# Eight tiles a turn in TensorE's expert loops, expert outputs added on VectorE alone, and a shorter reciprocal root

### What is the reference?

```python
def moe(x):                       # per token: top K of E experts, by router logits
    out = sum(weight[k] * (silu(x @ wg[e[k]]) * (x @ wu[e[k]])) @ wd[e[k]] for k in range(K))
    return out                    # layer 0: plus two shared experts; layer 1: without

x = layernorm(x + self_attention0(x))
x = layernorm(x + cross_attention0(x, ctx))
x = layernorm(x + moe0(x))        # E=64, K=4, hidden 64
x = layernorm(x + self_attention1(x))
x = layernorm(x + cross_attention1(x, ctx))   # with quantised q, k, v, probabilities
x = layernorm(x + moe1(x))        # E=8, K=2, hidden 512
```

### What does the change do?

TensorE's loop over tiles takes eight tiles a turn instead of four (its first eight tiles stand ahead of the loop, as four did), and reads 16 expert numbers at the start of a turn instead of 8. All additions of expert outputs are on VectorE; GpSimd has none, and its semaphore `added` is gone. In the first layer the additions for batches 2 and 3 stand in the first two steps of the next attention's loop, and the steps of the normalisation of tiles 4 to 7 are spread anew over the steps after. In the second layer the four batches are normalised in two halves of four tiles, and the first output DMA waits for the first half. A Newton step has three operations instead of four. The loops of VectorE, ScalarE, GpSimd and SyncE still take four tiles a turn.

```diff
@@ -310,7 +310,7 @@
         shared = ("g_psum", "silu_ready", "hid_ready")
         single = ("mask_ready", "exp_in", "exp_ready", "rank_psum", "e_ready", "e_psum", "routed", "x_ready", "placed")
         per_tile = ("t_psum", "t_ready", "gu_psum", "act_ready", "h_ready", "hT_psum", "hT_ready", "y_psum", "y_copied")
-        moe_sems = {n: sem(f"ffn_{n}") for n in per_batch + shared_batch + shared + single + per_tile + ("x_copied", "row_ready", "added")}
+        moe_sems = {n: sem(f"ffn_{n}") for n in per_batch + shared_batch + shared + single + per_tile + ("x_copied", "row_ready")}
         moe_sems["sent"] = [sem(f"ffn_sent{i}") for i in range(4)]
         moe_sems["loaded"] = [sem(f"ffn_loaded{i}") for i in range(4)]
         moe_sems["stored"] = [sem(f"ffn_stored{i}") for i in range(4)]
@@ -318,7 +318,7 @@
         FFN0 = Signals(moe_sems)
         FFN1 = FFN0.after({**{n: BATCH for n in per_batch + shared_batch}, **{n: BATCH * SHARED_HIDDEN // 128 for n in shared},
                            **{n: 1 for n in single}, "x_ready": 3, **{n: MOE0.tiles for n in per_tile},
-                           "x_copied": 2, "added": 3 * MOE0.picks, "row_ready": 1 + 2 * MOE0.picks,
+                           "x_copied": 2,  "row_ready": 1 + 2 * MOE0.picks,
                            "sent": 16 * TILES, "loaded": 16 * MOE0.tiles // 4,
                            "stored": 16 * MOE0.tiles // 4, "fetched": 16})
 
@@ -474,9 +474,9 @@
             tile_traffic(sp, MOE1, FFN1)
             fetch_outputs(MOE1, FFN1)
             rows_out, early = out.rearrange("(i p) d -> p i d", p=128), TILES - 4
+            sp.wait_ge(*FFN1("x_ready", 1))
+            sp.dma_start(rows_out[:, 0:early], x_res[:, 0:early]).then_inc(stored, 16)
             sp.wait_ge(*FFN1("x_ready", 2))
-            sp.dma_start(rows_out[:, 0:early], x_res[:, 0:early]).then_inc(stored, 16)
-            sp.wait_ge(*FFN1("x_ready", 3))
             sp.dma_start(rows_out[:, early:TILES], x_res[:, early:TILES]).then_inc(stored, 16)
             sp.wait_ge(stored, 32)
 
@@ -778,9 +778,9 @@
                         skip_runtime_bounds_check_because="routing clamps them to the experts there are")
                     return v
 
-                def turn(j, u, e_gu, e_d, first=True, second=True, third=True, fourth=True):
+                def turn(j, u, e_gu, e_d, first=True, second=True, third=True, fourth=True, loads=None):
                     if first:
-                        pe.wait_ge(*S("loaded", 16 * (j // 4 + 1) if isinstance(j, int) else j4_loads, u))
+                        pe.wait_ge(*S("loaded", 16 * (j // 4 + 1) if isinstance(j, int) else loads, u))
                         for kc in range(CHUNKS):
                             last = tr(bank[u % 2][:, kc * 128:(kc + 1) * 128], xg[u][:, kc * 128:(kc + 1) * 128], ident)
                         last.then_inc(S["t_psum"], 1)
@@ -815,21 +815,20 @@
                 row_d = 1 if small else 0
                 pe.wait_ge(*S("routed", 1))
                 pe.wait_ge(expert_loaded[moe.stage], 16 * 6)
-                ev, ed = experts(0, 0, 4), experts(row_d, 0, 4)
-                for j in range(4):
-                    turn(j, j, ev[j - 1] if j else None, ed[j - 3] if j == 3 else None,
+                ev, ed = experts(0, 0, 8), experts(row_d, 0, 8)
+                for j in range(8):
+                    turn(j, j % 4, ev[j - 1] if j else None, ed[j - 3] if j >= 3 else None,
                          second=j >= 1, third=j >= 2, fourth=j >= 3)
-                with pe.Fori(1, moe.tiles // 4) as q:
-                    j = q * 4
+                with pe.Fori(1, moe.tiles // 8) as q:
+                    j = q * 8
                     _, e = nc.values_load_multi_w_load_instructions(
-                        turn_experts[0:1].rearrange("p q u -> p (q u)")[:, bass.ds(q * 8, 8)], engines=PEe, min_val=0,
+                        turn_experts[0:1].rearrange("p q u -> p (q u)")[:, bass.ds(q * 16, 16)], engines=PEe, min_val=0,
                         max_val=moe.experts - 1, skip_runtime_bounds_check_because="routing clamps them")
-                    ev = e[0:4]
-                    ed = [nc.s_assert_within(v, 0, (moe.experts - 1) >> row_d, skip_runtime_bounds_check_because=
-                                             "they are halves of those experts") for v in e[4:8]]
-                    j4_loads = j * 4 + 16
-                    for u in range(4):
-                        turn(j + u, u, ev[u], ed[u])
+                    for u in range(8):
+                        at = u // 4 * 8 + u % 4
+                        turn(j + u, u % 4, e[at], nc.s_assert_within(
+                            e[at + 4], 0, (moe.experts - 1) >> row_d,
+                            skip_runtime_bounds_check_because="they are halves of those experts"), loads=j * 4 + 16 * (u // 4 + 1))
                 ev, ed = experts(0, moe.tiles - 1, 1), experts(row_d, moe.tiles - 3, 3)
                 for u in range(3):
                     turn(moe.tiles + u, u, ev[0], ed[u], first=False, second=u == 0, third=u <= 1)
@@ -1530,10 +1529,9 @@
                     step(V.tensor_scalar(bits, v.bitcast(i32), 1, None, ALU.logical_shift_right))
                     step(V.tensor_scalar(y.bitcast(i32), bits, -1.0, RSQRT_SEED, ALU.mult, ALU.add))
                 elif part < 6:
-                    step(V.tensor_tensor(r, y, y, ALU.mult))
+                    step(V.scalar_tensor_tensor(r, y, -0.5, y, ALU.mult, ALU.mult))
                     step(V.tensor_tensor(r, r, v, ALU.mult))
-                    step(V.tensor_scalar(r, r, -0.5, 1.5, ALU.mult, ALU.add))
-                    step(V.tensor_tensor(y, y, r, ALU.mult))
+                    step(V.scalar_tensor_tensor(y, r, 1.5, y, ALU.add, ALU.mult))
                 else:
                     for i in tiles:
                         last = V.tensor_scalar(x_res[:, i, :], y_acc[:, i, :], mean_var[:, i, 0:1], rs_y[:, i:i + 1],
@@ -1558,7 +1556,7 @@
 
             def late_norm(S, stage):
                 dve.wait_ge(*S("y_ready", BATCH))
-                normalise(LATE, Steps(dve, steps["ln"], stage, 17), S["x_ready"])
+                normalise(LATE, Steps(dve, steps["ln"], stage, 14), S["x_ready"])
 
             def add_rows(S, b):
 
@@ -1686,7 +1684,7 @@
 
             def heads(b, more):
                 step = Steps(dve, steps["cross0_heads"], b, 2 * GROUPS)
-                early = Steps(dve, steps["early_ln"], 0, 17)
+                early = Steps(dve, steps["early_ln"], 0, 14)
                 for i in range(GROUPS + 4):
                     if not more:
                         early_norm(S, i + 2, early)
@@ -1827,15 +1825,12 @@
                 for u in range(3):
                     turn(moe.tiles + u, u, second=u == 0, third=u <= 1)
 
-            def add_outputs(S, moe, step):
-
-                dve.wait_ge(*S("fetched", 16, 0))
+            def add_outputs(S, moe, step, b):
+
+                dve.wait_ge(*S("fetched", 16, b))
+                y = y_acc[:, 2 * b:2 * b + 2, :]
                 for k in range(moe.picks):
-                    step(V.tensor_tensor(y_acc[:, 0:2], y_acc[:, 0:2], picks_of(moe, 0)[:, k], ALU.add))
-
-            def norm_of(S, moe, tiles, step):
-                dve.wait_ge(*S("added", moe.picks * (tiles[-1] // 2)))
-                normalise(tiles, step, S["x_ready"])
+                    step(V.tensor_tensor(y, y, picks_of(moe, b)[:, k], ALU.add))
 
             def collect_logits(S, moe):
                 with dve.Fori(0, BATCH) as b:
@@ -1916,9 +1911,9 @@
                 query_blocks(0)
                 value_blocks(0)
 
-            add_outputs(S, MOE0, step)
-            normalise((0, 1), step, S["x_ready"])
-            norm_of(S, MOE0, (2, 3), step)
+            for b in range(2):
+                add_outputs(S, MOE0, step, b)
+                normalise((2 * b, 2 * b + 1), step, S["x_ready"])
             self1_in()
 
             def maxima(k):
@@ -1972,10 +1967,10 @@
                     maxima(k)
                 if k >= 2:
                     normalise_quad(k - 2)
-                if k == 0:
-                    dve.wait_ge(*FFN0("added", 3 * MOE0.picks))
+                if k < 2:
+                    add_outputs(FFN0, MOE0, step, k + 2)
                 if b == 0:
-                    for part in ((0, 1), (2, 3), (4, 5), (6,))[j]:
+                    for part in ((), (0, 1), (2, 3, 4), (5, 6))[j]:
                         norm_part(part, (4, 5, 6, 7), step, FFN0["x_ready"])
                 if j == 1 and b >= 1:
                     step(blocks_T(g_tok, g_ob))
@@ -1999,7 +1994,7 @@
 
             def full_heads(S, b, step, quantised, more):
 
-                early = Steps(dve, steps["early_ln"], 1, 17)
+                early = Steps(dve, steps["early_ln"], 1, 14)
                 for h in range(HEADS + 5):
                     if not more:
                         early_norm(S, h, early)
@@ -2121,10 +2116,10 @@
             route(S, MOE1, step)
```

(21 more changed lines are left out.)

### What did one profiled run look like?

The page is one execution under the profiler, slowest core; times in us unless marked ns, Lnnn a source line. Parts: engine busy times, 40 slices in busy tenths (PEclk is TensorE's granted clock), DMA queues, the critical chain, the costliest instruction groups (busy, mean ns, idle before and its releaser), DMA issues.

```text
span 1088.6 us, 17282 instructions
## 1 busy us (share of the span) xinstructions
PE 793.0 (73%) x4739; PEld 544.5 (50%) x4741; DVE 590.3 (54%) x2112; ACT 467.7 (43%) x1246; POOL 220.0 (20%) x232
## 2 busy tenths in 40 slices
PE   5897677767667888870788874779776634999970
PEld 3665445446555767760555643444443322666640
DVE  4557433545614665656667868667569430323327
ACT  1888443334113444430488770767576421111100
POOL 1210011000473666565000000000000033111122
PEclk9999799767797999995799996695898756999995
DMA  9950190000125555546000001900000002111003
GB/s 299 325 177 2 39 423 2 0 1 1 49 103 166 164 169 165 165 136 221 1 1 2 2 1 60 405 1 0 0 0 1 1 31 85 40 48 46 32 32 112
DMA packets 57860, 95.40 MB, mean 88 GB/s; under 512 B 6993, under 2 KB 49361, under 8 KB 56273
## 3 DMA queue, kind: packets, MB, share of 16 engines
q1 hardware_dynamic: 49200, 71.65, 20.1%
q0 software_dynamic: 8064, 22.08, 5.7%
q10 hardware_dynamic: 544, 1.05, 0.3%
HBM read 55.78 MB, written 38.97 MB: 87 GB/s over the span
## 4 chain that ended last, share of the span: by engine, by line
PE 54%; DVE 16%; ACT 12%; issue 10%; POOL 4%; DMA 3%; SPq 0%; DVEq 0%; ACTq 0%
PE psum L795 12%; PE psum L811 9%; PE psum L508 5%; POOL sorted_x L2199 4%; ACT expert_in L1393 3%; PE psum L1006 3%; PE psum L921 3%; PE psum L785 3%; PE psum L500 3%; PE psum L802 2%; PE psum L933 2%; PE psum L577 2%; PE psum L897 1%; PE psum L492 1%; PE psum L522 1%
## 5 line engine op out<-in xcount | busy, mean ns | idle before, releaser
L2207 POOL DMA_INDIRECT y_rows<-work x120 | 114.9, 958 | 197.7 <-DVE work L1818 182.4
L795 PE MATMUL psum<-expert_in,work 128*128 x576 | 148.8, 389 | 1.1 <-issue 1.1
L1794 DVE CAST work<-work 128x1 f32 (+1 forms) x120 | 18.5, 154 | 188.3 <-ACT work L1298 187.1
L811 PE MATMUL psum<-expert_out,work 128*128 x384 | 108.2, 395 | 1.2 <-DVE work L1818 0.7
L795 PEld LDWEIGHTS psum<-expert_in,work 128*128 128x128 f32 x576 | 87.1, 195 | 37.2 <-issue 36.5
L1290 ACT ACTIVATE work<-work 128x2 f32<-128x2 f32 x120 | 24.4, 203 | 165.3 <-PE psum L785 157.1
L785 PE MATMUL psum<-const,work 128*128 128x128 f32 x240 | 49.0, 287 | 54.4 <-DMA work<-sorted_x 38.2
L2142 POOL TENSOR_TENSOR work<-work,w_region 128x512 f32<-128x512 f32 x8 | 10.1, 1263 | 344.7 <-DVE y_acc L1567 205.4
L1468 ACT ACTIVATE work<-psum,work 128x256 f32<-128x256 f32 x128 | 70.9, 561 | 8.2 <-DVE work L2012 7.6
L811 PEld LDWEIGHTS psum<-expert_out,work 128*128 128x128 f32 x384 | 63.7, 191 | 13.1 <-issue 6.4
L785 PEld LDWEIGHTS psum<-const,work 128*128 128x128 f32 x240 | 32.5, 145 | 74.4 <-DMA work<-sorted_x 39.7
(11 more groups left out here) (247 smaller groups left out, 1628.9 us busy)
## 6 DMA issues: line engine op xcount, KB each, us to landing
expert_in<-in_expert_in SPq DMA_DIRECT2D x8, 2048.0 KB, 14.7
sorted_x<-expert_out SPq DMA_DIRECT2D x15, 1032.0 KB, 13.6
work<-sorted_x SPq DMA_DIRECT2D x120, 129.0 KB
expert_out<-in_expert_out SPq DMA_DIRECT2D x4, 2048.0 KB, 28.0
work<-y_rows SPq DMA_DIRECT2D x4, 1024.0 KB, 9.6
work<-y_rows SPq DMA_DIRECT2D x4, 512.0 KB, 5.4
y_rows<-work POOLq DMA_INDIRECT x120, 2.4
out<-x_res SPq DMA_DIRECT2D x2, 512.0 KB, 2.9
```

The costliest lines, as they stand in the source:

```text
L795: last = mm(dst, xgT[a][:, kc, :], w, start=kc == 0, stop=kc == 1)
L811: last = mm(bank[moe.y_banks[a]][:, 0:DIM], hidT[a][:, n * 128:(n + 1) * 128], w_d[:, bass.ds(e_d, 1), n, :], start=n == 0, stop=n == n_k - 1)
L2207: P.indirect_dma_start(out=y_rows[moe.stage], out_offset=bass.IndirectOffsetOnAxis(ap=y_to[:, j:j + 1], axis=0), in_=y_tile[j % 4], in_off ...
```

### What were the times without the change?

| | us |
|---|---|
| time before, median of 3 runs | 1091.81 (1087.3 to 1095.37) |
| the profiled execution, its own time | 1090.62 |
| its span in the profile | 1088.6 |
| granted TensorE clock, mean | 0.852 of full |

### What was expected?

It took TensorE as the limit of the first expert layer's tile loop, with pauses only between turns. Savings of 5 + 6.5 + 5 + 2 = 18.5 us led from 1091.8 to about 1073.5; it predicted 1074 us, range 1064 to 1084.

### What happened to the run time?

Run time went down by 2.7%.

The kernel after the change takes 1061.71 us, the median of four runs (1054.62, 1056.15, 1067.27 and 1069.42), against 1090.91 us for the kernel before in the same comparison (1087.3 to 1095.37). The ratio is 0.9729, with a 95% interval of 0.9690 to 0.9768. The profiled execution of the kernel after is one of the two short ones: 1054.62 us, a span of 1052.8 us, a mean granted clock of 0.872 against 0.852 before.

A forecast was written before the change was run, and what follows sets the result against it.

The forecast's parts named there:

- End of the first expert layer: End of the first expert layer: without GpSimd's additions TensorE starts 8 to 9 us earlier, 2 us lost, net 6.5 us.
- The 2 us to be lost in self attention 1: VectorE's next stage: eight additions moved there cost 5.8 us of VectorE, mostly in its waits; 2 us counted as lost.
- TensorE's loop: First expert layer's tile loop: 11 pauses left of 23, 5 us gained; nothing gained in the second expert layer.
- The tail: Kernel's end: eight additions, then two four-tile normalisations, end at 1080.2 against 1085.24, 5 us gained.
- The root elsewhere: Three or four other normalisations that are waited for: the shorter root takes 0.6 us from each, 2 us.
- The step that failed: The forecast's sum, 5 + 6.5 + 5 + 2 = 18.5 us, with no term for cross attention 1.
- three touched places: First expert layer's tile loop 5 us, that layer's end 6.5 net, the tail 5.

### Why was the prediction right in its direction and missed in its size?

**The main cause of the measured outcome.** About 21 of the 29.2 us (20.5 to 20.9 in the profiles) are savings in the three stretches that the change touches, and they stand in every profile of the whole change: 6.0 to 6.5 us in the first expert layer's tiles (161.1 before, 154.7 to 155.1 after), 9.3 to 9.6 at its end (22.9 before, 13.3 to 13.6 after) and 4.9 to 5.0 in the tail (29.3 before, 24.3 to 24.4 after). The rest goes with TensorE's granted clock in cross attention 1, a stage that the forecast held constant: 163.1 us at 0.76 in the profile before, 151.0 at 0.84 in the profile after. TensorE's busy time there for the same 640 multiplications fell from 131.21 to 119.05 us.

**End of the first expert layer, forecast 8 to 9 us gained and 2 lost again, so 6.5.** The mechanism was right and its size a little too small: 9.4 us. The forecast's reason was that the root's tiny operations wait while GpSimd adds. With the additions alone moved to VectorE and the old root kept, none of them was above 0.18 us in the chain at the first expert layer's end, and the stretch from the fetch to TensorE fell from 22.9 to 14.0 us; with the shorter root as well it is 13.5. The trace before shows the rhythm, in GpSimd's additions and in the chain on VectorE:

```profile
503.96 13.35 POOL L2218 TENSOR_TENSOR y_acc<-y_acc,work 128x512 f32<-128x512 f32 x10
```

```profile
505.28 0.18 DVE rs_t L1535
...
505.49 1.11 DVE rs_y L1536
...
506.62 0.17 DVE rs_t L1533
...
506.82 1.12 DVE rs_t L1534
...
511.99 2.78 DVE x_res L1539 x2
```

GpSimd's additions followed each other at 1.33 us (ten in 13.35 us), and VectorE's long operations, of 1.11 to 1.12 us, started at 504.14, 505.49, 506.82 and 508.17, 1.33 to 1.35 us apart, with one of 0.17 to 0.18 between. So VectorE got two operations through in each addition of GpSimd. Seven of the root's operations in this normalisation were long, some 6.6 us more in all. Larger operations were slowed too: the two of L1539, on 128x256 elements, took 2.78 us together, and 0.75 once GpSimd had no additions, 2.0 us more. The two-input product (L1534 before) fell from 1.12 to 0.17 us once GpSimd had no additions, and so did the one-input operation on integers (L1531). Through what GpSimd's additions slow VectorE's operations no run shows.

**The 2 us to be lost in self attention 1: not found.** Eight additions of 0.70 us moved into that stage, yet it took 172.6 us after against 171.7 before, and with the loops alone, where no addition had moved, 174.3. Its length varies by 2.6 us with a clock between 0.87 and 0.90 whatever was changed, and a smaller loss could hide in that. In the trace after VectorE still waits 3.38 us for TensorE just ahead of the first moved additions; they stand in waits it had anyway.

**TensorE's loop, forecast 5 us.** Measured 5.3 with the loops alone and 6.3 when they were taken out of the whole change. The forecast saw that the reading of expert numbers doubles in a turn: a pause is 1.24 us on average instead of 0.74. By an estimate from these two, eight more numbers cost 0.50 us, and 0.24 are left for the branch and the rest. The pauses together fell only from 16.2 us (22 of them in the trace, where the forecast counted 23) to 13.6; as much again came from the slower restart behind each pause, which the forecast had left out (two transposes 0.43 us instead of 0.22). In the second expert layer, where the forecast expected nothing, the tiles took 146.7 us before and after. At the returns of the doubled loop body the trace shows no wait beyond these pauses, the longest of 1.33 us.

**The tail, forecast 5 us.** Measured 5.0: 29.3 to 24.3 us. 3.8 of them came with the additions moved and the normalisations in two halves, the old root kept (25.5 us), and 1.8 with the shorter root alone (27.5 us). The two overlap a little, as a root beside GpSimd's additions was slower (L1534 before took 1.12 us in two of its three steps there, 0.17 in the normalisation after them).

**The root elsewhere, forecast 2 us: not shown.** Up to the first expert layer the kernels with the shorter root took 328.4 to 331.1 us, those with the old one 330.3 to 331.0. Whatever it gives lies in that spread.

**The step that failed.** The forecast's sum had 16.5 us for three touched places and 2 for shorter roots elsewhere, and took every other stage as fixed: cross attention 1 stood in it with nothing, and no reason was given. With 18.5 us it came to about 1073.5 (1091.8 less 18.5 is 1073.3). Measured were about 21 us in the three places, which gives 1070, nothing that can be shown of the 2, and a stage that isn't fixed, with most of the other 8 us. Cross attention 1 took 150.9 to 166.9 us over all profiles, at granted clocks of 0.84 to 0.70, and the two ends occur with the same program: the whole change took 1054.62 us in one run and 1076.02 in another, and of the 21.4 us between those profiles 19.2 lie in cross attention 1 and the products behind it. It isn't one part of the change either: with the shorter root alone it took 151.9 us, with the whole change but TensorE's loops back at four tiles 150.9, with the moved additions alone 162.0, and with the whole change and sixteen tiny fills on VectorE ahead of self attention 1 163.6. In the short form the clock is 0.96 or 0.97 for 30.72 us and then 0.60 or 0.61 for 10.24; in the long form it stays at 0.53 or 0.54 for 31 or 34 us at a time, and TensorE, busy 96% and 94% of two such stretches (84% of a third, which begins ahead of the stage), holds the stage up. Where TensorE had no matmuls, from the fetch to the next attention, the granted clock was 0.50, before and after. But in cross attention 1 it was 0.54 for 30.72 us with TensorE busy 29.63 of them, so TensorE's activity alone, as the profile counts it, does not say when the clock is high. What does, no run shows.

Over ten runs of the whole change, the four of the result and six later ones on another occasion, the median is 1072.7 us (the middle two are 1069.42 and 1076.02), close to the forecast; the four runs of the result gave 1061.71, as two of them, by their times and clocks (0.872 both), had the short form. How far the result lies from the forecast is therefore partly luck, as the short form came twice in its four runs and by the times at most once in the later six. That 1072.7 is so close is luck too: the sum was 2.5 us short of the 21 saved, and in the one later run with a profile cross attention 1 was longer than before (166.9 us against 163.1). The kernel before never took less than 1086.4 us in 34 runs, so its cross attention 1 seems not to have found the short form; whether the change made that form possible or only likelier is open.

What stays open is what selects the form. With the sixteen fills, 1.96 us of VectorE's time ahead of self attention 1, the times spread differently (five runs within 1066.9 to 1073.1, where the kernel without them had one at 1059.6 and five at 1076.0 to 1082.5). That would fit a dependence on when the stage's batches begin, but the fills did not make self attention 1 longer (172.7 us against 172.4 and 172.6), and no run set that moment at will. It is a guess, not shown.

### What carries over to other kernels?

Before work is given to GpSimd to relieve VectorE, look at what VectorE does at that moment: here twelve and six additions of 1.27 us on GpSimd stretched every second one in a chain of tiny dependent VectorE operations from 0.17 to 1.12 us, and with all of it on VectorE, at 0.70 us an addition, and one normalisation fewer at the end, the kernel took 1080.5 us instead of 1090.55. Each loop pause here cost its own length, 0.74 us on average, and a slower restart behind it (two transposes 0.43 us instead of 0.22), and turns of twice as many tiles that read twice as many register values got back little of the pauses' own time, 2.6 of 16.2 us, and about as much again from the restarts. Where a stage's granted clock swings between runs, profile the same kernel twice and cut the span at fixed events before a difference is given to a change: one stage here moved 16 us with nothing changed.

### What did the runs show of the hardware that was not expected?

- VectorE's operations on 128x2 elements took 1.11 to 1.12 us every second time while GpSimd's additions ran back to back at 1.33 us, and 0.17 to 0.18 otherwise; two normalising operations on 128x256 elements took 2.78 us together instead of 0.75.
- The same program ran cross attention 1 in 151.0 us at a granted clock of 0.84 and in 166.9 us at 0.70.
- Low stretches of the clock, of 30.72 us at 0.54 and 34.12 us at 0.53, had TensorE busy 29.63 and 32.03 us of them.
